# Slot embeddings and biases prepared once while the tokens load, and one reciprocal root for the tokens' layer norm and RMS norm

**Profile.** How to read it: one execution, slowest core, us unless ns; L and a number is a source line. 1 busy time by engine, 2 the same in 40 slices (tenths; PEclk the granted TensorE clock), 3 DMA queues, 4 the chain that set the end, 5 groups by cost and what they waited for, 6 DMA issues and landing times. The chain is left out here.

```text
span 2113.9 us, 44946 instructions
## 1 busy us (share of the span) xinstructions
PE 1902.0 (90%) x13345; PEld 1485.6 (70%) x13345; DVE 1756.8 (83%) x5183; ACT 1444.8 (68%) x3797; POOL 132.5 (6%) x124
## 2 busy tenths in 40 slices
PE   5989579999999999969988696899999999999589
PEld 4878457777777777747868474677777777777377
DVE  6867679999999999967875697799999999999687
ACT  3546167778778778845562584777787787788477
POOL 0012100000000000000020230000000000000042
PEclk9999779999999999989999697899999999999799
DMA  2002000000000000000010231000000000000032
GB/s 67 1 11 70 27 15 8 11 3 8 11 3 8 11 3 8 1 26 1 1 55 7 81 99 28 16 5 11 6 5 11 6 5 11 6 5 1 6 112 83
DMA packets 69838, 44.89 MB, mean 21 GB/s; under 512 B 9760, under 2 KB 62528, under 8 KB 69696
## 3 DMA queue, kind: packets, MB, share of 16 engines
q1 hardware_dynamic: 69696, 43.39, 7.2%
HBM read 32.80 MB, written 2.10 MB: 17 GB/s over the span
## 5 line engine op out<-in xcount | busy, mean ns | idle before, releaser
L513 ACT ACTIVATE a_prob<-a_prob,a_neg_max 128x512 f32<-128x512 f32 (+3 forms) x1024 | 571.6, 562 | 246.3 <-DVE a_neg_max L576 246.3
L576 DVE CUSTOM_DVE_ANT_0 a_prob<-bank,a_rel 128x512 f32<-128x512 f32 (+3 forms) x1024 | 430.4, 485 | 13.2 <-issue 9.5
L447 PE MATMUL bank<-ident,a_prob 128*128 128x128 f32 x2560 | 375.3, 278 | 14.7 <-DVE a_prob L605 7.3
L447 PEld LDWEIGHTS bank<-ident,a_prob 128*128 128x128 f32 x2560 | 291.1, 141 | 103.2 <-ACT a_pt L518 43.7
L605 DVE TENSOR_SCALAR a_prob<-a_prob,a_inv 128x512 f32<-128x512 f32 (+3 forms) x1024 | 314.7, 381 | 4.5
L464 PE MATMUL bank<-a_pt,a_v 128*64 128x512 f32 (+3 forms) x2048 | 303.9, 439 | 0.0
L464 PEld LDWEIGHTS bank<-a_pt,a_v 128*64 128x64 f32 x2048 | 135.5, 136 | 153.0 <-issue 119.3
L518 ACT COPY a_pt<-bank 128x512 f32<-128x512 f32 x384 | 218.2, 569 | 5.1 <-PE bank L447 5.1
L513 ACT ACTIVATION_READ_ACCUMULATOR a_prob<-a_prob,a_neg_max 128x1 f32 x1024 | 198.4, 194 | 0.0
L412 PE MATMUL bank<-a_k_pair,a_q_pair 64*128 64x128 f32 (+3 forms) x1024 | 181.5, 348 | 14.8 <-DVE a_k_pair L592 9.5
L583 DVE COPY a_pt<-bank 128x512 f32<-128x512 f32 x256 | 175.0, 683 | 7.7 <-PE bank L447 7.7
(11 more groups left out here) (240 smaller groups left out, 3708.9 us busy)
## 6 DMA issues: line engine op xcount, KB each, us to landing
t_w<-in_L_ffn_w SPq DMA_DIRECT2D x64, 256.0 KB, 3.8
early<-in_L_ffn_w SPq DMA_DIRECT2D x32, 256.0 KB, 3.1
a_xt_seq<-a_xt_hi SPq DMA_DIRECT2D x64, 64.0 KB, 1.8
a_xt_seq<-a_xt_lo SPq DMA_DIRECT2D x64, 64.0 KB, 1.9
x_tokens<-in_L_attn_x SPq DMA_DIRECT2D x4, 512.0 KB, 6.7
out<-x_tokens SPq DMA_DIRECT2D x8, 256.0 KB, 2.4
early<-in_L_attn_w_qkv SPq DMA_DIRECT2D x2, 512.0 KB, 4.8
a_wo<-in_L_attn_w_out SPq DMA_DIRECT2D x2, 512.0 KB, 5.6
```

The lines of the kernel that those rows point to most:

```text
L447: ins = pe.transpose(turn_to[c][:, col:col + P], prob[:, ring, u, src:src + P], ident[:])
L513: nc.scalar.activation(tile, tile, ACT.Exp, bias=neg_max[:, ring, o:o + 1], scale=-1.0, accum_out=total[:, ring, o:o + 1]).then_inc(s_e, 1)
L576: nc.vector.tensor_tensor_reduce(out=prob[:, ring, u, at:at + size], in0=score_at(u, i), in1=rel[:, T - size:T], scale=-slope, scalar=-MAS ...
```

**Old kernel.**

| | us |
|---|---|
| median of three runs | 2116.03 (2113.4 to 2116.92) |
| profiled execution, its own time | 2115.69 |
| profiled execution, span | 2113.9 |
| TensorE (PE) busy | 1902.0 (90%) |
| VectorE busy | 1756.8 (83%) |
| ScalarE busy | 1444.8 (68%) |
| `load_stream`: VectorE's last statistics end | 11.90 |
| s1: VectorE's first instruction to TensorE's first logits matmul | 12.74 to 27.08 |
| s2: the same | 934.39 to 948.81 |

**Task.**

```python
def _layernorm(x, axis=-1, eps=1e-05):
    m = jnp.mean(x, axis=axis, keepdims=True)
    v = jnp.var(x, axis=axis, keepdims=True)
    return (x - m) / jnp.sqrt(v + eps)
def rmsnorm(x, gamma):
    n = jnp.linalg.norm(x, axis=-1, keepdims=True)
    return x / jnp.maximum(n, 1e-12) * SCALE * gamma     # SCALE = 128 ** 0.5
# _L0_ffn_ref: 8 experts of 64 slots
xn = rmsnorm(x, norm_gamma)
sn = rmsnorm(slot_embeds, slot_norm_gamma)
logits = jnp.einsum('bnd,esd->bnes', xn, sn)
dispatch = jax.nn.softmax(logits, axis=1)
combine = jax.nn.softmax(logits.reshape(b, n, e * s), axis=-1)
slots = jnp.einsum('bnd,bnes->besd', xn, dispatch)
h = jnp.einsum('besd,edh->besh', slots, w1) + b1[None, :, None, :]
h = jax.nn.gelu(h, approximate=False)
eo = jnp.einsum('besh,ehd->besd', h, w2) + b2[None, :, None, :]
out = jnp.einsum('bmd,bnm->bnd', eo.reshape(b, e * s, DIM), combine)
# the whole
x = x + 0.5 * _L0_ffn_ref(_layernorm(x, axis=-1), ...)
x = x + _L0_attn_ref(_layernorm(x, axis=-1), ...)
x = x + 0.5 * _L0_ffn_ref(_layernorm(x, axis=-1), ...)
x = x + 0.5 * _L1_ffn_ref(_layernorm(x, axis=-1), ...)
x = x + _L1_attn_ref(_layernorm(x, axis=-1), ...)
x = x + 0.5 * _L1_ffn_ref(_layernorm(x, axis=-1), ...)
```

**Change tried.**

`load_stream` now also loads slot embeddings, gammas and biases, the embeddings and the identity ahead of the tokens and the others behind them. It normalizes, transposes and splits the embeddings and transposes the biases, into tiles that live through the kernel, with VectorE's share of it woven between the four parts of the tokens' statistics. Both dispatch phases use these tiles and no longer load or compute them. For the tokens, layer norm followed by RMS norm is computed as (x - mean) / sqrt(variance), with one root and one reciprocal, where before the RMS norm's factor had a chain of its own.

```diff
         self.early = self.sb("early", [P, 2, 2, HID])
+
+        self.emb_hi = self.sb("emb_hi", [P, SLOTS], F32R)
+        self.emb_lo = self.sb("emb_lo", [P, SLOTS], F32R)
+        self.b1_t = self.sb("b1_t", [P, E_SLOT * HB])
+        self.b2_t = self.sb("b2_t", [P, E_SLOT])
+        self.gammas = self.sb("gammas", [P, 2])
...
-def layer_norm_stats_on_vector(core, dve, st, s_stat, s_chain, s_var, s_root):
+def layer_norm_stats_on_vector(core, dve, st, s_stat, s_chain, s_var, s_root, rms=False):
...
-    nc.vector.tensor_scalar(st["ve"][:], st["var"][:], EPS, None, ALU.add).then_inc(s_var, 1)
+    if rms:
+        nc.vector.tensor_scalar(st["ve"][:], st["var"][:], EPS * 1e-24 / D, None, ALU.max).then_inc(s_var, 1)
+    else:
+        nc.vector.tensor_scalar(st["ve"][:], st["var"][:], EPS, None, ALU.add).then_inc(s_var, 1)
...
+        b1_t, b2_t = core.b1_t, core.b2_t
+        dispatch(core, pre, w, combine_t, slots_hi, slots_lo, half_inv)
...
+        gammas, emb_hi, emb_lo = core.gammas, core.emb_hi, core.emb_lo
...
-                sp.dma_start(emb[:], w["slot_embeds"].rearrange("e s d -> (e s) d")
-                             .rearrange("(k p) d -> p k d", p=P)).then_inc(s_in, 16)
-                sp.dma_start(gammas[:, 0:1], w["norm_gamma"].rearrange("(d o) -> d o", o=1)).then_inc(s_in, 16)
-                sp.dma_start(gammas[:, 1:2], w["slot_norm_gamma"].rearrange("(d o) -> d o", o=1)).then_inc(s_in, 16)
-                sp.dma_start(b1_rows[:], w["b1"].rearrange("e (k p) -> (e k) p", p=P)).then_inc(s_in, 16)
-                sp.dma_start(b2_rows[:], w["b2"]).then_inc(s_in, 16)
...
-                link = layer_norm_stats_on_vector(core, dve, st, s_stat, s_chain, s_var, s_root)
-
-                n2 = norm2[:, 0:NT]
-                link(nc.vector.tensor_tensor(n2, st["rstd"][:], st["rstd"][:], ALU.mult))
-                link(nc.vector.tensor_tensor(n2, n2, st["var"][:], ALU.mult))
-                link(nc.vector.tensor_scalar(n2, n2, float(D), None, ALU.mult))
-                dve.wait_ge(s_in, 16 * 5)
-                for k in range(ST):
-                    link(nc.vector.tensor_tensor_reduce(out=square[:], in0=emb[:, k], in1=emb[:, k], scale=1.0,
-                                                        scalar=0.0, op0=ALU.mult, op1=ALU.add,
-                                                        accum_out=norm2[:, NT + k:NT + k + 1]))
-
-                nc.vector.tensor_scalar(norm2[:], norm2[:], 1e-24, None, ALU.max).then_inc(s_norm2, 1)
-                dve.wait_ge(s_norm2, 1)
-                dve.wait_ge(s_norm, 1)
-                link(nc.vector.reciprocal(scale[:], norm[:]))
-                refine_root(nc, link, scale[:], norm2[:], scratch[:])
-                link(nc.vector.tensor_scalar(scale[:], scale[:], float(D) ** 0.5, None, ALU.mult))
-                link(nc.vector.tensor_tensor(scale[:, 0:NT], scale[:, 0:NT], st["rstd"][:], ALU.mult))
-                for k in range(ST):
-                    ins = nc.vector.tensor_scalar(emb[:, k], emb[:, k], scale[:, NT + k:NT + k + 1], None, ALU.mult)
-                ins.then_inc(s_emb, 1)
-                link(nc.vector.tensor_tensor(gamma2[:], gammas[:, 0:1], gammas[:, 1:2], ALU.mult))
+                layer_norm_stats_on_vector(core, dve, st, s_stat, s_chain, s_var, s_root, rms=True)
 
...
-                        ins = nc.vector.tensor_scalar(z[:, s, t], x[:, k], st["mean"][:, k, None], scale[:, k, None],
+                        ins = nc.vector.tensor_scalar(z[:, s, t], x[:, k], st["mean"][:, k, None], st["rstd"][:, k, None],
                                                       ALU.subtract, ALU.mult)
...
                 normed(0, 0)
-
-                dve.wait_ge(s_embm, 1)
-                nc.vector.tensor_scalar(emb_hi[:], bank[1][:], gamma2[:, 0:1], None, ALU.mult).then_inc(s_embh, 1)
-                dve.wait_ge(s_embh, 1)
-                nc.vector.scalar_tensor_tensor(out=emb_lo[:], in0=bank[1][:], scalar=gamma2[:, 0:1],
-                                               in1=emb_hi[:].bitcast(F32), op0=ALU.mult,
-                                               op1=ALU.subtract).then_inc(s_embt, 1)
                 zt_low(0, 0)
                 normed(1, 1)
-                dve.wait_ge(s_bt, 1)
-                nc.vector.tensor_copy(b1_t[:], bank[7][:, 0:E_SLOT * HB]).then_inc(s_btc, 1)
-                nc.vector.tensor_copy(b2_t[:], bank[7][:, P:P + E_SLOT]).then_inc(s_btc, 1)
                 steps(step, dve.Fori)
...
-                act.wait_ge(s_norm2, 1)
-                nc.scalar.activation(norm[:], norm2[:], ACT.Sqrt).then_inc(s_norm, 1)
...
-                pe.wait_ge(s_in, 16 * 5)
-                pe.transpose(sums[:, 0:E_SLOT * HB], b1_rows[:], ident[0:E_SLOT * HB, 0:E_SLOT * HB])
-                pe.transpose(sums[:, P:P + E_SLOT], b2_rows[:], ident[0:E_SLOT, 0:E_SLOT]).then_inc(s_bt, 1)
-                pe.wait_ge(s_emb, 1)
-                for k in range(ST):
-                    ins = pe.transpose(bank[1][:, P * k:P * k + P], emb[:, k], ident[:])
-                ins.then_inc(s_embm, 1)
-
...
-                pe.wait_ge(s_embt, 1)
-                pe.wait_ge(s_btc, 2)
                 steps(step, pe.Fori)
...
 
 
-def load_stream(core, tokens, identity):
...
-    core.end_phase()
+    ST = SLOTS // P
+    nc, ident, bank = core.nc, core.ident, core.bank
+    gammas, emb_hi, emb_lo, b1_t, b2_t = core.gammas, core.emb_hi, core.emb_lo, core.b1_t, core.b2_t
+    with ExitStack() as ctx:
+        def sb(name, shape, dt=F32):
+            return core.sb(f"l_{name}", shape, dt, ctx)
+
+        emb = sb("emb", [P, ST, D])
+        square = sb("square", [P, ST, D])
+        norm2, norm = sb("norm2", [P, ST]), sb("norm", [P, ST])
+        scale, scratch = sb("scale", [P, ST]), sb("scratch", [P, ST])
+        gamma2 = sb("gamma2", [P, 1])
+        b1_rows = sb("b1_rows", [E_SLOT * HB, P])
+        b2_rows = sb("b2_rows", [E_SLOT, D])
+        s_part = [core.sem(f"x{i}_in") for i in range(PARTS)]
+        s_emb_in, s_ident, s_in, s_stat = core.sem("embeds_in"), core.sem("identity_in"), core.sem("inputs_in"), core.sem("x_stats")
+        s_chain, s_norm2, s_norm = core.sem("chain"), core.sem("norm2"), core.sem("norm")
+        s_emb, s_embm, s_embh = core.sem("embeds_normed"), core.sem("embeds_turned"), core.sem("emb_hi")
+        s_embt, s_bt, s_btc = core.sem("emb_lo"), core.sem("biases_turned"), core.sem("biases_copied")
+        with nc.Block() as block:
+            @block.sync
+            def _(sp):
+                sp.dma_start(emb[:], w["slot_embeds"].rearrange("e s d -> (e s) d")
+                             .rearrange("(k p) d -> p k d", p=P)).then_inc(s_emb_in, 16)
+                sp.dma_start(ident[:], identity).then_inc(s_ident, 16)
+                for i in range(PARTS):
+                    tiles = slice(part * i, part * (i + 1))
+                    sp.dma_start(core.x[:, tiles], tokens[:, tiles]).then_inc(s_part[i], 16)
+                sp.dma_start(gammas[:, 0:1], w["norm_gamma"].rearrange("(d o) -> d o", o=1)).then_inc(s_in, 16)
+                sp.dma_start(gammas[:, 1:2], w["slot_norm_gamma"].rearrange("(d o) -> d o", o=1)).then_inc(s_in, 16)
+                sp.dma_start(b1_rows[:], w["b1"].rearrange("e (k p) -> (e k) p", p=P)).then_inc(s_in, 16)
+                sp.dma_start(b2_rows[:], w["b2"]).then_inc(s_in, 16)
+
+            @block.vector
+            def _(dve):
+                links = [0]
+
+                def link(ins):
+                    links[0] += 1
+                    ins.then_inc(s_chain, 1)
+                    dve.wait_ge(s_chain, links[0])
+
+                def x_stats(i):
+                    dve.wait_ge(s_part[i], 16)
+                    for k in range(part * i, part * (i + 1)):
+                        nc.vector.bn_stats(core.tile_stats[:, k], core.x[:, k]).then_inc(s_stat, 1)
+
+                dve.wait_ge(s_emb_in, 16)
+                for k in range(ST):
+                    link(nc.vector.tensor_tensor_reduce(out=square[:, k], in0=emb[:, k], in1=emb[:, k], scale=1.0,
+                                                        scalar=0.0, op0=ALU.mult, op1=ALU.add,
+                                                        accum_out=norm2[:, k:k + 1]))
+                nc.vector.tensor_scalar(norm2[:], norm2[:], 1e-24, None, ALU.max).then_inc(s_norm2, 1)
+                dve.wait_ge(s_norm2, 1)
+                x_stats(0)
+                dve.wait_ge(s_norm, 1)
+                link(nc.vector.reciprocal(scale[:], norm[:]))
+                refine_root(nc, link, scale[:], norm2[:], scratch[:])
+                link(nc.vector.tensor_scalar(scale[:], scale[:], float(D) ** 0.5, None, ALU.mult))
+                for k in range(ST):
+                    ins = nc.vector.tensor_scalar(emb[:, k], emb[:, k], scale[:, k:k + 1], None, ALU.mult)
+                ins.then_inc(s_emb, 1)
+                x_stats(1)
+                x_stats(2)
+                dve.wait_ge(s_in, 64)
```

(49 more changed lines are left out.)

**Estimate beforehand.** VectorE was taken to set the pace where the change acts, with TensorE waiting. Gains of 5.7 us in the second block and 0.8 net in the first made 6.5: 2109.5 us, 8 times in 10 between 2105.5 and 2113.0.

**After the run.**

| | before | after |
|---|---|---|
| median, us | 2115.62 (2113.4 to 2116.92, 8 runs) | 2109.03 (2106.47 to 2112.56, 8 runs) |
| profiled execution, own time / span, us | 2115.69 / 2113.9 | 2109.13 / 2107.3 |
| mean granted clock of TensorE | 0.955 | 0.958 |
| VectorE's last statistics in the load phase end, us | 11.90 | 17.35 |
| s1: VectorE's first instruction to first logits matmul, us | 12.74 to 27.08 (14.34) | 18.69 to 27.56 (8.87) |

A forecast was written before the change was run, and what follows sets the result against it.

The forecast's parts named there:

- 5.7 us for it: Second block: 5.4 us from normalizing tokens right behind their reciprocal root, about 0.3 us from dropped bias copies, reaching the end.
- a net gain of 0.8 us: First block: gains as much as the second in its dispatch phase, less a load phase about 4.9 us longer.
- The dispatch phase: First block's dispatch: claimed to gain as much as the second block, 5.7 us.
- The mis-sized term: Load phase: claimed to end about 4.9 us later, from moved VectorE work and later tokens, less small idle gaps filled.
- The moved work among the statistics: Load phase: embeddings' refinement, scaling, gamma product and split, about 4.2 us that VectorE must do among the statistics.
- The tokens' first part: Load phase: tokens land about 0.9 us later behind 320 KB of embeddings and identity.
- The milder loss that was feared: Load phase: gammas and biases land late behind 2 MB of tokens, stopping VectorE before its last statistics; costs some us.
- The feared clock: TensorE's mean granted clock falls from 0.955 to 0.947, adding 16 us: 2125.6 us; any slowdown over 0.2% had chance 0.04.

The follow-up runs named there:

- the fold alone: Kernel before, with only the tokens' layer and RMS norm merged into one root; embeddings and biases still prepared in both dispatch phases: 2113.85 us, ratio 0.999.

**Why the prediction was right in its sum, and where its parts were off.**

**The main cause.** The kernel went from 2115.62 to 2109.03 us because VectorE's work ahead of the second soft-mixture block's first logits shrank: from VectorE's first instruction of that block to the first logits matmul 14.42 us became 8.86, a gain of 5.56 us. The prediction gave 5.7 us for it, by reading off the gap between the tokens' finished reciprocal root (937.74 us) and their normalization (943.14 us) and adding the bias copies. After the change normalization starts at 937.62 us, right behind the root that ends at 937.59. With embeddings and biases prepared in the first block's dispatch instead of the load phase and kept for the second, all else as changed, the kernel took 2109.07 us with 8.87 us in the second block: the gain does not need the load phase.

**Both parts are needed, and neither carries it.** With the fold alone the kernel took 2113.85 us (ratio to before 0.999, 0.9981 to 1.0), with the preparation in the load phase alone 2114.66 (0.9995, 0.9985 to 1.0005), with both 2109.03. In the second block they save 0.20, 2.61 and 5.56 us. Before, one maximum, root, reciprocal and refinement served tokens and embeddings in the same instructions, with 36 columns where the tokens alone have 32; the second block of the kernel before:

```profile
939.84 0.18 DVE L802 TENSOR_SCALAR s_norm<-s_norm 128x36 f32<-128x36 f32 x1
...
941.48 0.20 DVE L649 TENSOR_TENSOR s_scale<-s_scale,s_scratch 128x36 f32<-128x36 f32 x1
...
941.93 0.19 DVE L808 TENSOR_TENSOR s_scale<-s_scale,s_st_rstd 128x32 f32<-128x32 f32 x1
```

From the maximum's start at 939.84 us to that of the last product at 941.93 they take 2.1 us, and they go only when neither needs them. Taking the tokens out merely makes them narrower: a product over 4 columns took 0.16 us, over 36 columns 0.20. The Trainium skill, in "VectorE: DVE Perf Modes", section "The TRN2 errata", says that VectorE pays a fixed extra cost per instruction, which weighs most on small operands; these two durations agree. The fold alone also ran into the input loads: VectorE waited 1.15 us for them in the second block.

**The first block: sign wrong, size small.** Predicted was a net gain of 0.8 us; the trace shows the first logits 0.48 us later (27.56 against 27.08 us). The dispatch phase did gain 5.47 us (14.34 to 8.87), as foreseen. The mis-sized term was the load phase: predicted 4.9 us longer, its last statistics ended 5.45 us later, and VectorE's idle time at the barrier behind it grew from 0.84 to 1.35 us, 5.95 in all. Two errors worked against each other. The moved work among the statistics had been priced at about 4.2 us, from a stretch that also held a product of the tokens alone; it took 3.6 (8.99 to 10.97 and 14.07 to 15.71 us), and 3.0 net of the gaps that it filled. The tokens' first part was expected about 0.9 us later behind 320 KB of embeddings and identity (the figures it was worked out from, 512 KB every 1.8 us, give 1.1); VectorE took it up 2.48 us later (7.43 against 4.95 us) and stood 2.24 us for it. Loading that part first removed the wait and ended the load phase 0.68 us earlier; the time, 2109.23 us, does not show it. The milder loss that was feared, gammas and biases landing late, did not come: VectorE made the gamma product at 14.07 us, right behind the third part's statistics and without a wait.

**The sum.** The two blocks' first logits account for 5.56 - 0.48 = 5.1 us, the medians for 6.6; the interval of the ratio, 3.8 to 8.5 us, holds both. So 2109.5 us met 2109.03 partly because 1.5 us that no term had foreseen made up for the 1.3 us too many in the first block. The same count of first logits falls short of the measured gain in the four other kernels too, by 0.1 to 1.6 us. In the profiled executions the lead goes on wandering behind the second block's logits: 5.7 us there, 8.0 at the next block's start (1160.7 to 1152.7), 9.3 at the second attention's (1292.3 to 1283.0), 6.0 at the last block's (1981.4 to 1975.4), 6.6 at the end. Why those stages differ is left open: their code is untouched.

**The feared clock.** The strongest way to slower was a lower granted clock of TensorE: 0.947 instead of 0.955 was priced at 16 us, by scaling all 1902 us of its busy time. The clock came out at 0.958. By the same scaling that rise alone would be worth 6.0 us, so it is a rival for the whole gain. The traces speak against it: TensorE's busy time fell by 2.2 us (1902.0 to 1899.8), and 1.5 of these are the transposes that the second block no longer does. And among executions with the same mean clock of 0.956 the kernel before took 2115.2 us on average (10 executions) and the changed one 2111.0 (3). A clock of 0.947 never occurred. Over the 22 executions of the kernel before, at 0.952 to 0.958, a straight line through the times falls by about 0.7 us per 0.001, where the risk had been priced at 2; whether the clock sets the time there, or both follow something else, is not shown.

**What to carry to other kernels.**

Price a change by the stretch between the value that is ready and the instruction that wants it, on the engine that sets the pace: that gap (5.4 us) gave the gain almost exactly, while either half of the change alone was worth 1.3 us or less. Where two computations share instructions, taking out one narrows them and saves next to nothing, so look for the pair. And work moved beside a load is hidden only if its engine idles there: VectorE had hardly any idle time after the first tokens, 3.0 of the 3.6 us moved there lengthened the phase, and the loads ahead of the tokens another 2.5. The whole gain stayed when the work was moved back and only its repetition left out, so the benefit was in doing the work once, not in doing it early.

**What the runs showed of the hardware.**

Putting 320 KB ahead of the tokens cost the first part far more than its share: VectorE took it up 2.48 us later, where 512 KB had followed each other every 1.8 us. The transfer rates of the first 30 us, in 40 slices of 0.75 us, GB/s, kernel before:

```profile
GB/s 0 0 76 126 341 346 293 292 288 292 290 291 232 19 0 0 0 0 125 223 31 44 337 320 206 220 223 52 8 0 0 0 0 0 0 0 0 0 0 0
```

and the changed kernel:

```profile
GB/s 0 0 72 266 175 144 282 290 309 343 309 287 282 280 163 57 3 0 0 0 0 0 0 0 0 22 316 334 185 251 251 51 0 0 0 0 0 0 0 0
```

Between 3.0 and 4.5 us the rate fell to 175 and 144 GB/s, where it had been 341 and 346. Why is not shown.

TensorE began s2's logits at the lower of its two clock levels in both kernels, and stayed there for different times. Busy times by engine (count), then granted clock, DMA share and GB/s, in two stretches from the first logits on, kernel before:

```profile
948.80:952.70 3.90, 3.90 (x11) 3.13 (x10) 1.39 (x2) 1.47 (x4) 0.00 (x0) 0.50 0.02 4
952.80:955.00 2.20, 2.20 (x11) 1.82 (x10) 1.97 (x4) 1.28 (x5) 0.00 (x0) 0.96 0.00 0
```

and the changed kernel:

```profile
943.10:945.70 2.60, 2.60 (x8) 2.12 (x7) 0.69 (x1) 0.21 (x1) 0.00 (x0) 0.50 0.02 6
945.90:948.00 2.10, 2.10 (x11) 1.70 (x10) 1.91 (x4) 2.08 (x6) 0.00 (x0) 0.98 0.00 0
```

At 0.50, 1.2 GHz, a logits matmul took 0.63 us, at 2.4 GHz 0.40. By the timelines, the first logits matmul shorter than 0.63 us began 3.98 us after the first of all before (952.79) and 2.70 us after it in the changed kernel (945.80). The engine's work just before was short groups of transposes in both. Three matmuls fewer ran at the lower level, each 0.43 instead of 0.23 us behind the one before it, which gives back about 0.6 us (an estimate from these rows) that the prediction had not counted. Whether the change caused it is not shown: in s1 the same stretch lasted 3.99 us before, 3.56 in the changed kernel and 4.84 with the tokens' first part loaded first, whose code in that block is the same. The Trainium skill, in "TensorE: Matmul & The Clock Gate", section "What's actually happening", says that the array starts throttled, that activity releases it, and that the number of slow matmuls varies from run to run for the same kernel; the two levels in these rows agree, and the variation for one kernel is not shown by them. In the first 60 us the recorded clock reads 1.00 even where logits matmuls take 0.63 us, so there the level is read from durations.
